# A batch's row of maxima: seven 1x128 matmuls and a copy, or one 7x128 matmul, a copy and a small DMA

### Which function is being tuned?

```python
q_hk = (hidden_q @ Wq.T).reshape(Bv, Sv, H, K)            # 16 heads, K = 128
q_big = jnp.einsum('bshk,hkq->bshq', q_hk, w_kc_q)        # layers 1, 3: rotated
q_r = jnp.einsum('bshq,hqr->bhsr', q_big, W_qr)
k_r = jnp.einsum('bld,hdr->bhlr', kv_r, W_kr)             # kv_r: rotated context
scores = jnp.einsum('bhsr,bhlr->bhsl', q_r, k_r)
attn = jax.nn.softmax(scores, axis=-1)                    # over 1500 context rows
ctx_c = jnp.einsum('bhsl,bld->bhsd', attn, kv_r)
ctx_lat = jnp.einsum('bhsd,hkd->bhsk', ctx_c, w_kc_kv)
...
return ctx @ Wo.T
```

### What does the change do?

For every batch but a layer's first, one matmul takes the whole 128x7 tile of maxima as its stationary operand and gives 7x128 in one PSUM bank. ScalarE copies that to a tile of 7 partitions in SBUF, waits for its own copy and issues a DMA that lays the seven rows out as the one row of 896 in the queries' buffer. TensorE's wait ahead of the row matmul names an exponential one half tile earlier, since one bank is written and not two. The scores' wait for the row becomes a wait for the DMA. A layer's first batch is made as before.

```diff
@@ attend
         tot = sb("tot", [P, CH])
+        row_tiles = sb("row_tiles", [TT, P])
...
+        row_copied, row_in = sem("row_copied"), sem("row_in")
@@ max_row (TensorE)
                 pe.wait_ge(max_done, NM * (b + 1))
                 if b:
-                    pe.wait_ge(exp_done, halves(b - 1, TL - 2, 1))
+                    pe.wait_ge(exp_done, halves(b - 1, TL - 2, 0))
+                    nc.tensor.matmul(ps_s[0:TT, 0, 0:P], neg_max[b % 2][:], net.ident_r[:],
+                                     start=True, stop=True).then_inc(row_mm, 1)
+                    return
                 for j in range(TT):
                     last = nc.tensor.matmul(ps_s[0:1, j // 4, (j % 4) * P:(j % 4 + 1) * P], neg_max[b % 2][:, j:j + 1],
                                             net.ident_r[:], start=True, stop=True)
@@ scores (TensorE)
-                    pe.wait_ge(row_done, b + 1)
+                    if b:
+                        pe.wait_ge(row_in, 16 * b)
+                    else:
+                        pe.wait_ge(row_done, 1)
@@ row (ScalarE)
                 act.wait_ge(row_mm, b + 1)
+                if b:
+                    nc.scalar.activation(row_tiles[:], ps_s[0:TT, 0, 0:P], ACT.Copy).then_inc(row_copied, 1)
+                    act.wait_ge(row_copied, b)
+                    act.dma_start(q_max[b % 2][DC:DC + 1, :].bitcast(F32), row_tiles[:]).then_inc(row_in, 16)
+                    return
                 nc.scalar.activation(q_max[b % 2][DC:DC + 1, :], ps_s[0:1, 0:2].rearrange("p a k -> p (a k)")[:, 0:NQ],
                                      ACT.Copy).then_inc(row_done, 1)
```

### What does the profiler show before the change?

One profiled execution on the slowest core, in us unless ns is written; L12 is line 12 of the kernel. 1 busy time (PEld: TensorE's weight loads), 2 busy tenths in 40 slices (PEclk: granted clock), 3 DMA queues, 4 the chain that ended last, 5 costly groups with the idle time before them and its releaser, 6 DMA issues. The chain is left out here.

```text
span 2526.8 us, 34893 instructions
## 1 busy us (share of the span) xinstructions
PE 2326.3 (92%) x11959; PEld 1666.0 (66%) x11959; DVE 1537.9 (61%) x1759; ACT 1075.5 (43%) x2118; POOL 1291.7 (51%) x746
## 2 busy tenths in 40 slices
PE   7899999995899989989999987987898999999878
PEld 5666666654799976556666655776664666666568
DVE  3468888855344447756776754553676667767334
ACT  3456555551444422235545441244221545454345
POOL 0077887870233325547777760012343777777313
PEclk9899999997899999979999997898997999999979
DMA  4222222201344431132323201003222223231023
GB/s 125 69 69 57 69 69 61 63 16 28 101 112 117 115 87 48 33 78 60 81 57 84 58 16 25 1 18 106 55 62 50 57 65 76 57 85 45 1 92 106
DMA packets 139330, 162.47 MB, mean 64 GB/s; under 512 B 68566, under 2 KB 111728, under 8 KB 139200
## 3 DMA queue, kind: packets, MB, share of 16 engines
q1 hardware_dynamic: 139200, 160.78, 25.4%
HBM read 130.06 MB, written 19.66 MB: 59 GB/s over the span
## 5 line engine op out<-in xcount | busy, mean ns | idle before, releaser
L988 DVE TENSOR_REDUCE L_neg_max<-L_ps_max 128x1 fp32r<-128x1500 f32 x327 | 561.6, 1717 | 304.4 <-PE L_ps_max L822 302.0
L1063 POOL TENSOR_TENSOR L_total<-L_total,L_prob 125x896 f32<-125x896 f32 x288 | 621.8, 2159 | 40.8 <-POOL L_total L1063 0.4
L946 ACT ACTIVATE L_prob<-L_ps_s 125x448 f32<-125x448 f32 x864 | 400.5, 561 | 315.9 <-PE L_ps_s L856 315.5
L854 PE MATMUL L_ps_s<-L_q,L_k_all 128*125 128x448 f32 x864 | 319.1, 369 | 0.0
L1063 POOL TENSOR_TENSOR L_total<-L_prob 125x896 f32<-125x896 f32 x48 | 109.3, 2277 | 287.0 <-ACT L_prob L946 287.0
L822 PE MATMUL L_ps_max<-L_k_all,L_q 128*128 128x500 f32 x747 | 229.7, 417 | 12.3 <-DVE L_neg_max L988 8.3
L856 PE MATMUL L_ps_s<-net_h_high,L_k_low 65*125 65x448 f32 x624 | 229.2, 367 | 0.0
L1063 POOL TENSOR_TENSOR L_total<-L_total,net_hT 125x896 f32<-125x896 f32 x96 | 209.0, 2177 | 13.7 <-ACT L_prob L946 0.9
L822 PEld LDWEIGHTS L_ps_max<-L_k_all,L_q 128*128 128x128 f32 x747 | 134.9, 194 | 107.1 <-issue 77.0
L856 PE MATMUL L_ps_s<-net_h_high,net_h_low 65*125 65x448 f32 x528 | 197.4, 374 | 0.0
L1529 POOL TENSOR_TENSOR L0f_hid<-L0f_prod,L0f_gate 128x448 f32<-128x448 f32 x72 | 89.4, 1246 | 209.0 <-DVE L0f_prod L1501 209.0
(11 more groups left out here) (440 smaller groups left out, 4719.7 us busy)
## 6 DMA issues: line engine op xcount, KB each, us to landing
L0f_gate<-gates SPq DMA_DIRECT2D x72, 224.0 KB, 3.7
L_k_all<-kv_high SPq DMA_DIRECT2D x40, 375.0 KB, 6.8
net_h_high<-L_q SPq DMA_DIRECT2D x48, 224.0 KB, 2.8
L3f_gate<-gates SPq DMA_DIRECT2D x16, 448.0 KB, 3.8
net_cT<-in_L_xattn_Wq SPq DMA_DIRECT2D x24, 256.0 KB, 2.8
net_cT<-in_L_xattn_Wo SPq DMA_DIRECT2D x48, 128.0 KB, 2.3
rope_raw<-in_ctx SPq DMA_DIRECT2D x16, 375.0 KB
kv_rows<-rope_kv SPq DMA_DIRECT2D x16, 375.0 KB
```

Of the source, the lines that this page charges most:

```text
L854: nc.tensor.matmul(ps_s[0:KP, (n - 1) % 4, 0:CH], k_all[b % 3][:, t * KP:(t + 1) * KP], net.q[:, b, c * CH:(c + 1) * CH], start=True, stop ...
L946: nc.scalar.activation(prob[(TL * b + t) % NP][:, c * CH:(c + 1) * CH], ps_s[0:KP, (halves(b, t, c) - 1) % 4, 0:CH], ACT.Exp).then_inc(exp ...
L988: nc.vector.tensor_reduce(neg_max[b % 2][:, j:j + 1], three, AX.XY, ALU.max, negate=True).then_inc(max_done, 1)
L1063: nc.gpsimd.tensor_tensor(total[b % 2][:], prob[TL * b % NP] if t == 1 else total[b % 2][:], prob[(TL * b + t) % NP], ALU.add).then_inc(po ...
```

### How fast was the old version?

| | before |
|---|---|
| median of 3 runs | 2532.04 us (2527.24 to 2532.68) |
| profiled execution | 2528.56 us, span 2526.8 us |
| TensorE matmuls busy (PE) | 2326.3 us, 92% |
| TensorE weight loads (PEld) | 1666.0 us, 66% |
| VectorE (DVE) | 1537.9 us, 61% |
| GpSimd (POOL) | 1291.7 us, 51% |
| ScalarE (ACT) | 1075.5 us, 43% |
| mean granted TensorE clock | 0.94 of full speed |

### What was predicted before the run?

TensorE's queue was taken to bound the attention stages: 2532 us minus 16 for 45 boundaries of 0.36 us gives 2516, plus a microsecond for stray late landings: 2517 us, range 2507 to 2545.

### What happened to the run time?

Run time went up by 4.1%.

| | before | after |
|---|---|---|
| median | 2532.36 us (2527.24 to 2535.38) | 2635.1 us (2627.39 to 2640.66) |
| ratio, 95% interval | | 1.0406 (1.0374 to 1.0437) |
| profiled execution | 2528.56 us, span 2526.8 us | 2640.66 us, span 2638.9 us |
| mean granted TensorE clock | 0.940 | 0.920 |

A forecast was written before the change was run, and what follows sets the result against it.

The forecast's parts named there:

- What sets the pace: Attention stages: TensorE's queue runs on across a batch's boundary, so shortening it there shortens the kernel unless something new makes it wait.
- The gain of one matmul in place of seven: Row matmuls at a boundary: removing six of seven gives back 0.36 us, or 16 us over 45 boundaries.
- ScalarE's shorter copy: ScalarE's copy at a boundary: falls from 0.91 us to about 0.3, bringing nothing by itself as ScalarE is idle there.
- The time to spare: Between DMA issue and the scores' first weight load: 3.2 us, of which a 2.0 us landing leaves 1.2 spare.
- The landing under load: Layers 1 and 3: the small DMA passes between the bulk loads' packets with some delay, mostly within the spare 1.2 us.
- The strongest way to a slower kernel: Small DMA queues behind the loads, landing after 4.2 us; TensorE waits 1.0 us at 30 boundaries: 2546 us.

### Why was the prediction wrong?

Here a layer's stage runs from its first boundary to the end of its last batch, and the row is the 3.5 KB DMA of maxima.

**What sets the pace: right.** TensorE's queue at a boundary was said to bound the kernel. In layer 0, and in layers 1 and 3 of a kernel whose bulk loads were issued only after the row had landed, what was taken from that queue came back: 5.0, 5.2 and 5.1 us of stage. The kernel as a whole gained 12.1 us (2531.2 to 2519.1) of the 16 forecast; outside these stages some of it went again, in a stretch with a granted clock of 0.85 where it had been 0.87.

**The gain of one matmul in place of seven: right.** 0.36 us per boundary was forecast; layer 0's stage of 14 boundaries became 5.0 us shorter (404.8 to 399.8 us), which is 0.36 each, and layers 1 and 3 gave 0.36 to 0.37 once nothing delayed the row. ScalarE's shorter copy (0.27 us, forecast about 0.3) gave nothing by itself, as said.

**The time to spare: right.** Some 3.2 us were counted between the issue and the scores. With no load issued before it landed, the row landed 1.9 us after the issue (2.0 forecast), 1.4 us before the scores' first weight load.

**The landing under load: this step failed, and it is the main cause.** The small DMA was expected to pass between the packets of the bulk loads with some delay, mostly within the spare 1.2 us. In layers 1 and 3 it did not. SyncE issues 1.35 MB (low parts and queries just ahead of the row, keys just behind), and the DMA engines ran full at some 210 GB/s. At the boundary looked at, the row was issued at 1265.59, its first packet moved after 1268.9, its last near 1271, and the scores' matmul started at 1271.96, 6.4 us after the issue, where 1.9 is the landing with no load in the way. TensorE waited 72.1 us in all for such rows. That ScalarE has a queue of its own did not help. With those loads issued only after the row had landed, and nothing else changed, the kernel took 2519.1 us instead of 2635.1, and was faster than before by 0.55% (0.39 to 0.71). With only the two loads of keys held back it took 2547.3 us. The Trainium skill, in "DMA: Bandwidth & Descriptors", under "Issuing engines are not separate DMA queues", says that DMAs started by different engines run on the same 16 DMA engines and interleave; the trace agrees, with ScalarE's 14 packets in the same 2.2 us as 98 of SyncE's. Its section "Queues, rings and completion order" has each DMA engine take turns between queues packet by packet; the trace shows such a mixture only from 1268.9 on, after 3.3 us in which SyncE's 170 packets alone moved.

**A missing term: the clock.** The strongest way to a slower kernel was told with a landing of 4.2 us and 1.0 us of waiting at 30 boundaries, 2546 us. The mechanism was the one that came about, but scores started 6.4 us after the issue in the median, the waits averaged 2.7 us (27 of them), and the sum had no term for what a wait does to TensorE's clock. After the wait at the boundary looked at, the granted clock fell to 0.50 for about 3 us (1.2 GHz for 2.4), and matmuls of the scores took 0.57 us in place of 0.37. Over the stages of layers 1 and 3 the mean granted clock was 0.96 and 0.94 where before it was 1.00. With 12 extra matmuls put into each wait, the clock stayed at 1.00 in these stages and the kernel took 2602.7 us, 32 less, though the extra matmuls and the waits left behind them cost more than the waits they filled (80 us against 72). The Trainium skill's page "TensorE: Matmul & The Clock Gate", under "Part 1: The HAM clock gate", says that the clock of the array is set by how busy it has been; the traces agree, with 0.50 granted after 3 us in which TensorE was busy for 0.32.

The sum, made again with what was measured: 45 boundaries give back 16 us; the waits for the row cost 72 us; the clock costs 44 us, an estimate from its means (0.04 of the 433 us of layer 1 and 0.06 of the 442 us of layer 3). That is 2532 - 16 + 72 + 44 = 2632 us, and 2635.1 were measured.

### What carries over to other kernels?

A small DMA on a critical path is costed by what else is moving when it is issued, not by its landing alone: the same 3.5 KB released the engine that waited for it after 1.9 us with no other load in the way, and after 6.3 us among 1.35 MB of prefetches. Look up in the timeline which bulk loads start at the same event, and let them, which have a whole batch of slack, wait for the small one; here a queue on another engine was no way past them. Where the wait is TensorE's, add to it the time at half clock that follows: here an estimated 44 us on top of 72 of waiting.

### What did the runs show of the hardware that was not expected?

- Loads issued after the small DMA delayed it as well: with the keys held back, the median time from issue to scores in layers 1 and 3 fell from 6.4 to 4.4 us. The changed kernel shows it too: at the last but one boundary of layer 1, which has the 600 KB of low parts and queries ahead of the row but no keys behind it, it was 3.8 us. Whether the keys overtake the row where descriptors are made or in the engines was not tried and stays open.
- Not every load ahead of the row delayed it: in layer 0 a load of 224 KB, issued 1.05 us before the row, left its first packet at 1.4 us after the issue, as with no load at all; with 600 KB ahead, and the keys held back, it came after 2.6 us in the median.
- Waits of 2.2 to 3.5 us, between stretches in which TensorE was busy throughout, were followed by half clock at 19 of 28 boundaries. Their length alone does not tell which: after a wait of 2.22 us in layer 3 the mean granted clock was 0.62 from 2037 to 2046 us, and after one of 2.82 us in layer 1 it was 1.00 from 1333 to 1350.
- Adding 336 matmuls made a kernel 32 us faster (2635.1 to 2602.7 us).
